# Gate bias added in the copy of the scores on VectorE, and the normalised input added to h on GpSimd

**Profiler page.** One profiled execution on the slowest core, in us unless ns is written; L12 is line 12 of the kernel. 1 busy time (PEld: TensorE's weight loads), 2 busy tenths in 40 slices (PEclk: granted clock), 3 DMA queues, 4 the chain that ended last, 5 costly groups with the idle time before them and its releaser, 6 DMA issues.

```text
span 5400.6 us, 70054 instructions
## 1 busy us (share of the span) xinstructions
PE 4444.9 (82%) x20803; PEld 1999.7 (37%) x20803; DVE 3931.6 (73%) x6680; ACT 2149.2 (40%) x2850; POOL 2320.2 (43%) x1533
## 2 busy tenths in 40 slices
PE   6878888888878888888887888778888788887886
PEld 3226342263413534144341543316333163331633
DVE  6797758877498765977569775697657976579773
ACT  1442345424353253532535325352254523444233
POOL 2683117731286311953129422394114931259311
PEclk7878888798977898788987879878798788987888
DMA  5340324412243312433124231251322413134032
GB/s 205 132 165 34 66 71 147 157 39 49 83 161 130 72 39 79 160 111 75 37 96 171 85 75 49 102 175 62 80 68 105 172 54 71 61 128 168 34 72 90
DMA packets 188180, 531.09 MB, mean 98 GB/s; under 512 B 22830, under 2 KB 67218, under 8 KB 180306
## 3 DMA queue, kind: packets, MB, share of 16 engines
q1 hardware_dynamic: 179370, 502.16, 29.6%
q0 software_dynamic: 8368, 23.73, 1.3%
HBM read 457.91 MB, written 67.11 MB: 97 GB/s over the span
## 4 chain that ended last, share of the span: by engine, by line
PE 39%; DVE 26%; issue 19%; ACT 5%; POOL 4%; DVEq 3%; DMA 3%; SPq 1%; POOLq 0%; ACTq 0%
DVE buf_scan L1788 7%; DVE part_max L1925 5%; PE ps L1455 4%; PE ps L1400 4%; PE ps L1178 3%; PE ps L1437 3%; PE ps L1368 3%; PE ps L1304 2%; PE ps L1130 2%; PE ps L1326 2%; POOL buf_scan L774 2%; PE ps L1198 2%; DVE buf_du L1812 2%; PE ps L1243 2%; PE ps L1218 2%
## 5 line engine op out<-in xcount | busy, mean ns | idle before, releaser
L774 POOL TENSOR_TENSOR buf_scan<-buf_scan,buf_decay 128x1024 f32<-128x1024 f32 x512 | 1196.7, 2362 | 180.6 <-DVE buf_scan L1788 180.6
L1925 DVE TENSOR_REDUCE part_max<-ps 128x1 f32<-128x512 f32 (+3 forms) x1216 | 731.3, 656 | 250.0 <-PE ps L1403 177.7
L1042 ACT ACTIVATE buf_decay<-ps 128x1024 f32<-128x1024 f32 (+2 forms) x640 | 590.2, 939 | 641.8 <-PE ps L1437 639.3
L958 ACT ACTIVATE ps<-buf_delta,neg_a 128x1024 f32<-128x1024 f32 x512 | 572.5, 1118 | 681.2 <-DVE buf_scan L1788 677.0
L1218 PE MATMUL ps<-buf_scan,ident 64*64 64x512 f32 x4096 | 766.1, 832 | 34.6 <-POOL buf_scan L774 33.9
L1208 PE MATMUL ps<-w_v,pick_state 96*128 96x512 bf16 x1024 | 419.6, 502 | 319.2 <-DVE xT L1769 172.1
L817 POOL TENSOR_SCALAR_AFFINE_SELECT buf_decay<-buf_decay 128x256 f32<-128x256 f32 (+1 forms) x384 | 184.3, 485 | 1147.3 <-ACT buf_decay L1042 1146.0
L1788 DVE TENSOR_TENSOR_SCAN buf_scan<-ps,xT 128x1024 f32<-128x1024 f32 x256 | 580.6, 2278 | 24.4 <-ACT ps L958 23.8
L1788 DVE TENSOR_TENSOR_SCAN buf_scan<-ps,xn 128x1024 f32<-128x1024 f32 x256 | 581.2, 2278 | 16.6 <-ACT ps L958 16.2
L1208 PEld LDWEIGHTS ps<-w_v,pick_state 96*128 96x128 bf16 x1024 | 69.1, 105 | 916.5 <-DVE xT L1769 370.0
L783 POOL TENSOR_TENSOR buf_du<-buf_du,g 128x512 f32<-128x512 f32 x128 | 162.3, 1268 | 517.3 <-DVE buf_du L1812 517.3
(11 more groups left out here) (249 smaller groups left out, 7504.6 us busy)
## 6 DMA issues: line engine op xcount, KB each, us to landing
buf_decay<-c_rows_dram SPq DMA_DIRECT2D x512, 512.0 KB, 3.8
qk_parts<-buf_delta SPq DMA_DIRECT2D x32, 768.0 KB, 5.3
buf_u<-qk_parts SPq DMA_DIRECT2D x192, 128.0 KB, 5.8
buf_delta<-in_c_trig SPq DMA_DIRECT2D x9, 2048.0 KB, 8.7
buf_decay<-sorted_h_dram SPq DMA_DIRECT2D x9, 1920.0 KB, 7.8
sorted_out_dram<-buf_scan SPq DMA_DIRECT2D x27, 640.0 KB, 3.3
w_stream<-in_w_moe SPq DMA_DIRECT2D x8, 2048.0 KB, 9.0
w_stream<-w_sorted SPq DMA_DIRECT2D x8, 2048.0 KB, 8.1
```

The lines of the kernel that those rows point to most:

```text
L774: nc.gpsimd.tensor_tensor(scan[:, k % RING, :], scan[:, k % RING, :], c_rows[:, k % RING, :], ALU.mult).then_inc(read_out.sem, 1)
L958: nc.scalar.activation(decay[decay_slot(k)], delta[:, c, :], ACT.Exp, scale=neg_a[:, n, c:c + 1]).then_inc(decay_ready.sem, 1)
L1042: nc.scalar.activation(probs_view(n % PROBS, cols, heads), heads_view(2 + 2 * (n % SLOTS), cols, heads), ACT.Exp, scale=float(DH) ** -0.5) ...
L1925: nc.vector.tensor_reduce(part_max[:, i, s0 // HALF, heads[0]:heads[-1] + 1], raw_view(bank, cols, heads), AX_X, ALU.max)\
```

**Old kernel.**

| what | before |
|---|---|
| median time | 5391.27 us |
| profiled execution, time and span | 5402.32 us, 5400.6 us |
| busy share of the span: PE, DVE, ACT, POOL | 82%, 73%, 40%, 43% |
| granted TensorE clock over the span, share of full | 0.845 |
| granted clock at 400.0 to 410.0, 410.0 to 416.4, 416.4 to 424.4, 424.4 to 432.0 and 432.0 to 465.0 us | 0.85, 0.70, 0.76, 0.80, 1.00 |
| PE busy at 416.4 to 424.4 us | 8.00 of 8.00 us |
| bias products L1313 on the chain of the first sequence | 8 pairs: five of 0.31 us, three of 0.52 us |
| the same in the last sequence (5014 to 5023 us) | 8 pairs: five of 0.31 us, three of 0.52 us |

**Computes.**

```python
def _L0_ffn_ref(x, gate_W, gate_b, W1, b1, g1, be1, W2, b2, g2, be2):
    xf = x.reshape(BN, D)
    gate_scores = xf @ gate_W + gate_b
    topk_scores, topk_idx = jax.lax.top_k(gate_scores, K_TOP)
    weights = jax.nn.softmax(topk_scores, axis=-1)

    def expert(w1, bb1, gg1, bbe1, w2, bb2, gg2, bbe2):
        h = jax.nn.relu(_layernorm(xf @ w1 + bb1, gg1, bbe1))
        return _layernorm(h @ w2 + bb2, gg2, bbe2)
    all_out = jax.vmap(expert)(W1, b1, g1, be1, W2, b2, g2, be2)
    exp_out = all_out[topk_idx, jnp.arange(BN)[:, None]]
    out = jnp.sum(weights[..., None] * exp_out, axis=1)
    return (out + xf).reshape(B, N, D)
...
h = h + _L0_ffn_ref(_layernorm(h, axis=-1), ...)
```

**Modification.** The gate's bias is loaded onto all 128 partitions; the products of ones with the bias are gone; VectorE's copy of the scores from PSUM becomes an addition of the bias. The sum of h and xn moves from VectorE to GpSimd, behind its last multiplication of the scan; VectorE waits for it ahead of the first addition of the product of gate and be2 to h. A clearing of `top` stands in the place of the clearing of the row of ones.

```diff
--- before.py
+++ after.py
@@ -189,7 +189,6 @@
         ident_bf = sb("ident_bf", [P, P], BF16)
         mask_rows = sb("mask_rows", [P, P], BF16)
         mask_cols = sb("mask_cols", [P, P], BF16)
-        ones_row = sb("ones_row", [1, P])
         ones_bf = sb("ones_bf", [BIAS_ROWS, P], BF16)
         vocab_col = sb("vocab_col", [P, 1])
         norm_w = sb("norm_w", [P, D])
@@ -211,7 +210,7 @@
         skip_diag = sb("skip_diag", [P, EC, P // 2])
         pick_state = sb("pick_state", [3 * 2 * NS, 2 * NS, P], BF16)
         gate_w = sb("gate_w", [P, DC, NE])
-        gate_b = sb("gate_b", [1, NE])
+        gate_b = sb("gate_b", [P, NE])
 
         bias = sb("bias", [BIAS_ROWS, 2 * NE + 1, D], BF16)
         g1 = sb("g1", [P, NE, DC])
@@ -469,6 +468,7 @@
         gate_turned = signal("gate_turned", 1)
         gate_T_ready = signal("gate_T_ready", 1)
         be_mm = signal("be_mm", NT // 2)
+        xn_added = signal("xn_added", 1)
         be_added = signal("be_added", NT // 2)
         hid_mm = signal("hid_mm", STEPS)
         hid_stats = signal("hid_stats", STEPS)
@@ -529,7 +529,7 @@
             (a_log, a["a_log"]), (norm_w[:, :], a["tok_norm_w"].partition_broadcast(P)),
             (dt_w, a["dt_w"]), (dt_b, a["dt_b"]), (bc_w, a["bc_w"]), (bc_b, a["bc_b"]),
             (pick_state, a["c_pick_state"].bitcast(BF16)), (out_w, a["out_w"]), (out_w_turned, a["out_w_turned"]),
-            (gate_w, a["gate_w"]), (gate_b, a["gate_b"]), (g1, a["g1"]), (be1, a["be1"]),
+            (gate_w, a["gate_w"]), (gate_b, a["gate_b"].partition_broadcast(P)), (g1, a["g1"]), (be1, a["be1"]),
             (g2, a["g2"].partition_broadcast(P)), (be2, a["be2"]), (w_o, a["w_o"]),
             (ident_bf, a["c_ident_bf"].bitcast(BF16)), (mask_cols, a["c_mask_cols"].bitcast(BF16)),
         ]
@@ -703,7 +703,7 @@
             pool.memset(ids[:, :, 0:TAPS - 1], -1).then_inc(ids_clear.sem, 1)
             pool.memset(xT[:, :, 0:1], 0.0).then_inc(preset.sem, 1)
             pool.memset(xT[:, :, S + 1:S + 2], 0.0).then_inc(preset.sem, 1)
-            pool.memset(ones_row[:, :], 1.0).then_inc(preset.sem, 1)
+            pool.memset(top[:, :], 0.0).then_inc(preset.sem, 1)
             pool.memset(ones_bf[:, :], 1.0).then_inc(preset.sem, 1)
             pool.memset(bias[:, :, :], 0.0).then_inc(preset.sem, 1)
             pool.memset(rms_eps[:, :], RMS_EPS).then_inc(preset.sem, 1)
@@ -776,6 +776,8 @@
                     if k + LEAD + 1 < TILES_IN_SCAN and BY_POOL[k + LEAD + 1]:
                         pool_drive(k + LEAD + 1)
 
+                pool.wait_ge(ln_norm.sem, ln_norm.at(b, 2 * NT))
+                nc.gpsimd.tensor_tensor(h[:, :, :], h[:, :, :], xn[:, :, :], ALU.add).then_inc(xn_added.sem, 1)
                 for s in range(STEPS):
                     e, p = s // (NT // 2), s % (NT // 2)
                     tiles = slice(2 * p, 2 * p + 2)
@@ -1308,10 +1310,8 @@
                         pe.wait_ge(xT_ready.sem, xT_ready.at(b, 8))
                         for i in range(NT):
                             for c in range(DC):
-                                mm(ps[:, 4, i * NE:(i + 1) * NE], xT[:, c, span(i)], gate_w[:, c, :],
-                                   start=(c == 0), stop=False)
-                            last = mm(ps[:, 4, i * NE:(i + 1) * NE], ones_row[:, :], gate_b[:, :],
-                                      start=False, stop=True)
+                                last = mm(ps[:, 4, i * NE:(i + 1) * NE], xT[:, c, span(i)], gate_w[:, c, :],
+                                          start=(c == 0), stop=(c == DC - 1))
                         last.then_inc(gate_mm.sem, 1)
                     if k >= 2:
                         s = k - 2
@@ -1839,14 +1839,12 @@
                         dve.wait_ge(out_gated.sem, out_gated.at(b, s + 1))
                         normalise(1, s, z2, out_norm)
 
-                all_xn = xn[:, :, :].rearrange("p i n -> p (i n)")
-                dve.drain()
-                tt(all_h, all_h, all_xn, ALU.add)
                 expert_stage(0)
                 expert_stage(1)
 
                 dve.wait_ge(gate_mm.sem, gate_mm.at(b, 1))
-                nc.vector.tensor_copy(scores4[:, :, :], ps[:, 4, 0:NT * NE].rearrange("p (i e) -> p i e", e=NE))
+                tt(scores4[:, :, :], ps[:, 4, 0:NT * NE].rearrange("p (i e) -> p i e", e=NE),
+                   gate_b[:, :].unsqueeze(1).to_broadcast([P, NT, NE]), ALU.add)
                 dve.drain()
                 nc.vector.tensor_reduce(top[:, :], scores4[:, :, :], AX_X, ALU.max)
                 for e in range(NE):
@@ -1881,6 +1879,9 @@
                     if 3 <= k < 3 + NT // 2:
                         p = k - 3
                         dve.wait_ge(be_mm.sem, be_mm.at(b, p + 1))
+                        if p == 0:
+                            dve.wait_ge(xn_added.sem, xn_added.at(b, 1))
+                            alone(dve)
                         tt(all_h[:, p * HALF:(p + 1) * HALF], all_h[:, p * HALF:(p + 1) * HALF], ps[:, 4 + p % 2, :],
                            ALU.add).then_inc(be_added.sem, 1)
                     if k >= STEPS:
```

**Effect.** Run time stayed within half a per cent, down by 0.34%.

The change makes the kernel 0.34% faster: 5373.16 us (median of 6 runs, 5370.91 to 5379.86) against 5393.19 us (6 runs, 5386.67 to 5398.48), ratio 0.9966 with a 95% interval of 0.9953 to 0.9979. By the medians that is 20.0 us.

What follows compares the result with a forecast made beforehand. The prediction took TensorE, busy without a gap from the first hidden product, as the bound where the change acts. Eight sequences times 3.8 us saved made 30 us, so 5361 us, range 5341 to 5379 us.

Steps and rivals of the forecast that it cites:

- the 30 us that were thought likeliest: Whole kernel: eight sequences times 3.8 us saved, giving the predicted 5361 us.
- TensorE bounds the kernel at the gate: From the first hidden product TensorE is busy without a gap; VectorE idles 39.0 us at the copy of the scores.
- The bias products are worth 25 us in eight sequences: At the gate: five pairs of 0.31 us and three of 0.52 us leave TensorE's chain, 3.1 us a sequence.
- The addition costs no more than the copy: At the copy of the scores: adding the bias costs VectorE no more than the copy did.
- The move of the sum is worth nothing: After the sum VectorE idles 2.37 us for the first hidden product anyway; GpSimd should take about 5 us.
- The clock decides the rest, some 3.8 us a sequence come through: Clock falls near the end of the gate's small products, returns within the dense hidden products; 3.8 us a sequence saved.
- the slow stretch at the gate: Dense work starts about 3 us sooner; if the low-clock stretch shortens too, a sequence gains some 4 us.
- its strongest way to a slower kernel: Later stretches shift into worse clock phases, 5 us a sequence, ending at about 5402 us; chance of slower 0.05.
- the 2.5 us that were to come if the slow stretch only moved: At the gate: low-clock stretch keeps its length, so only eight bias pairs at full clock are saved, 2.5 us.
- The 5 us at the most: At the gate: at most about 5 us can come through, as then TensorE would wait for the gate.

Runs made afterwards that it cites:

- the four of the experiments: Bias part alone, 5362.54 us; move of the sum alone, 5386.88 us; change with last two expert steps filled, 5350.15 us; kernel before with those steps filled, 5377.09 us.

**Why the prediction was right in its direction and range, and half as large again as the gain.**

The kernel took 5373.16 us, 20.0 us less than the kernel before. That lies inside the range given (12 to 50 us) and is two thirds of the 30 us that were thought likeliest.

**The main cause.** The bias products stood on TensorE's chain, and the change takes them off it. From the first gate product to the copy of the scores a sequence took 8.31 us and takes 3.67 us: 4.64 us, of which 3.1 us are the bias pairs and 1.5 us the gate's own products, which now run in one piece and at the full clock. In seven of eight sequences 2.15 us of this are given back in the last expert steps, where TensorE's clock now falls earlier. So the expert stretch (the gate and the sixteen expert steps) is 2.5 us shorter in each of seven sequences and 5.4 us in the first, 22.9 of the 23.4 us between the two profiled spans. With the bias part of the change alone the kernel took 0.9949 of the time before (95% interval 0.9933 to 0.9966); with the move of the sum alone 0.9998 (0.9988 to 1.0008).

**TensorE bounds the kernel at the gate.** Right. VectorE's wait for the gate went from 39.0 to 1.9 us in all, and it was TensorE that both ended it before and gained from the change.

**The bias products are worth 25 us in eight sequences.** Right as to their own size, 3.1 us a sequence. It left out that the gate's own products would speed up: four of them took 0.54 us between bias pairs at the full clock and 0.94 us at the lower one, and take 0.43 us now.

**The addition costs no more than the copy.** Right: 191 ns against 192 ns.

**The move of the sum is worth nothing.** Right in the kernel before: with the sum moved to GpSimd and the bias products left in place, 5386.88 us against 5386.79 us. The sum was estimated at 5 us on GpSimd and took 4.51 us. Beside the bias part this is not shown: that part alone gained 24.2 us and the whole change 20.0 us, in two sets of runs whose intervals overlap.

**The clock decides the rest, some 3.8 us a sequence come through.** This step was mis-sized, in two places that partly cancel. The first is at the gate. About 4 us were to come if the slow stretch at the gate became shorter: 3.1 us from the bias products, and the rest could only be the 0.9 us that the dense products behind the gate lost to the clock. It did become shorter (1079.4 to 1086.2 us in the second sequence before, 1073.0 to 1076.4 us after). But the dense products right behind the gate took 3.12 us there, against 2.58 us before; only in the first sequence did they come down to 1.73 us. The 1.5 us of the gate's own products stood in for them, so that 4.6 us came through at the gate, near the 4 us for another reason, which is luck.

The second place is further down, and the sum had no term for it. In the last expert steps of sequences two to eight the clock falls earlier than before. In the second sequence the second last product with the second weights took 1.89 us before and 3.58 us after, the last one 2.52 and 2.98 us, at a granted clock of 0.54 in the stretch of the first where it had been 1.00. The prediction had later stretches in worse clock phases only as its strongest way to a slower kernel, at 5 us a sequence; it happened, at 2.15 us.

That this loss is the clock's, and not that of the sum on GpSimd, is shown by two runs. With the bias part alone, the sum left on VectorE, the two products took 3.58 and 3.02 us. In the kernel with the whole change and TensorE kept busy in its last two waits of the experts, by eight products a sequence whose result nobody reads, both took 1.89 us at a clock of 1.00, the stretch came from 102.53 down to 99.73 us, and that kernel took 0.9920 of the time before (0.9904 to 0.9937). That it is the earlier start of the work that moves the fall is argued and not shown: no run shifted the work without taking any away.

Of the figures, the 3.8 us are not worked out from anything; they lie between these 4 us and the 2.5 us that were to come if the slow stretch only moved. The 5 us at the most make 40 us, or 5351 us, while the range went down to 5341 us, and its case of a slower kernel, 5 us a sequence lost against the 30 us won, adds up to 5401 us rather than 5402 us.

The Trainium skill (TensorE: Matmul & The Clock Gate, HAM oscillation — how this bites in real kernels) describes TensorE losing its clock over waits between groups of products, so that the next group starts cold; the waits there are for DMA, some 3 to 5 us long. The traces agree only in part: after the change the product that took 3.58 us stands right behind a wait of 1.97 us, but before the change the same product stood behind a wait of 1.98 us and took 1.89 us at the full clock.

**What stays open.** The first sequence escapes the loss (a stretch of 99.57 us against 102.53 us): the records show that there the clock stays full behind the gate and in the second last product, but what set it so was not tried. Between one expert stretch and the next the execution after took from 4.2 us less to 2.6 us more than the one before, and outside the stretches 0.5 us less in sum. That they come out so nearly equal there is partly luck: over the profiled executions of these two kernels and the four of the experiments the time outside the eight stretches ranges from 4537 to 4560 us. One place where they differ is the last products of the attention of the second sequence; TensorE's timeline, before:

```profile
1387.71 7.17 PE L1469 MATMUL ps<-w_o,xT 128*128 128x256 f32 x32 [0.69 <-ACT xT L843]
```

and after:

```profile
1378.94 9.24 PE L1469 MATMUL ps<-w_o,xT 128*128 128x256 f32 x31 [0.69 <-ACT xT L845]
```

The granted clock was 0.50 for 10.2 us there (1373.4 to 1383.6 us) after the change, and for 3.4 us (1383.2 to 1386.6 us) before.

**What to carry to other kernels.**

On a TensorE that is busy without a gap tiny products have a price: a bias of four numbers took 3.1 us a sequence. It went into an addition that takes VectorE no longer than the copy in its place (191 ns against 192 ns). Whoever takes work off TensorE should look beyond the place of the change: the same waits further down may meet a lower clock, and a part of the gain (here 2.15 of 4.64 us) can be lost there. A move from one engine to another brought nothing where the first engine then waits for a third: VectorE's idle time ahead of its next instruction, 2.37 us before, told so beforehand and became 5.13 us.

**What was not expected of the hardware.**

Less work did not mean less time at the lower clock. In the expert stretch of sequences two to eight TensorE spent 23.1 us at the lower level before and 24.0 us after, by the clock's records, though the stretch had become 2.5 us shorter. Eight products of no use, 3.8 us of TensorE's busy time in a sequence, brought that down to 14.4 us and made the kernel faster by 12.4 us than the bias part of the change alone.

The clock also fell where TensorE showed no idle time. After the change, in the second sequence, it was busy for all of the 3.60 us of the gate's small products (1068.5 to 1072.1 us) and went on without a gap, and at 1073.0 us the granted clock fell to 0.50.

The pattern of the clock repeats almost exactly: in seven sequences of the profiled execution the stretch after the change is 102.51 to 102.54 us long, and the same product takes 3.56 to 3.58 us in each.
